# First turns reordered in a pipelined decoder layer, and one causal pass for both blocks

## The diff under test

- The first high and low part of x are made before the first weights are rounded. The queue loads xT of sequence 0 first, and its x and context later.
- The products for M and Mc come ahead of the first scores and the first retrieval on TensorE. They stood after the first output projection. Eight warm-up passes now stand ahead of the first weight products; the nine ahead of the first qkv step and the nine ahead of the first scores are gone, or one is left.
- The mask tiles are filled on GpSimd after the first low part of x (before: after that of the context). The low parts of w1 and w2 are cut up over the context steps of sequences 1, 2 and 3.
- The lags of GpSimd are all smaller by 3, with the order kept. The largest lag of all engines falls from 9 to 6, and the loop is entered after 8 turns (before: 12).
- In the causal scores of the second softmax, the mask is added to both query blocks by one pass of 256 columns (before: two of 128).

```diff
@@ -44,8 +44,8 @@
     "gpsimd": [
-        ("cpv", 7), ("ln5", 8), ("ln3", 7), ("out1", 5), ("pv", 6), ("xs", 4), ("w1", 7), ("ln4", 7),
-        ("ln2", 6), ("sc", 4), ("x2sum", 7), ("y1", 9), ("cx", 4),
+        ("cpv", 4), ("ln5", 5), ("ln3", 4), ("out1", 2), ("pv", 3), ("xs", 1), ("w1", 4), ("ln4", 4),
+        ("ln2", 3), ("sc", 1), ("x2sum", 4), ("y1", 6), ("cx", 1),
@@ -230,7 +230,7 @@
         REST = {n: i + 1 for i, n in enumerate(("qkv_lo", "o_lo", "o_lo2", "M_lo", "Wcv_lo", "v_lo", "W1_lo", "rw_lo"))}
-        FFN_REST = {n: i + 1 for i, n in enumerate(("w1_lo", "w2_lo"))}
+        FFN_REST = {"w1_lo": 4, "w2_lo": 8}
@@ -307,19 +307,20 @@
                     fetch(coef[:, :, n * CH:(n + 1) * CH], rows(w), "attn")
-                load(0, 0)
+                sp.dma_start(xT_sb[0][:, :, :], xT[0].rearrange("(k p) t -> p k t", p=P)).then_inc(s_xT[0], 16)
...
+                fetch(b1_rest, fb1.rearrange("(c m) -> c m", m=P), "b1")
...
                 sp.dma_start(mirror, hankel).then_inc(made["pow_dma"], 16)
-                fetch(b1_rest, fb1.rearrange("(c m) -> c m", m=P), "b1")
...
                 fetch(raw["d"][:, :, :], rows(WckT), "Mc")
+                sp.dma_start(ctx_sb[0][:, :, :], ctxT[0].rearrange("(k p) t -> p k t", p=P)).then_inc(s_ctx[0], 16)
+                sp.dma_start(x_sb[0][:, :, :], x[0].rearrange("(t p) e -> p t e", p=P)).then_inc(s_x[0], 16)
@@ -383,14 +384,30 @@
             pool.tensor_copy(power_of[:, :], power_step[:, :]).then_inc(made["power_of"], 1)
+            pool.memset(ident[:, :], 0.0).then_inc(made["ident"], 1)
+            pool.wait_ge(made["ident"], 1)
+            pool.affine_select(out=ident[:, :], in_=ident[:, :], compare_op=ALU.not_equal, fill=1.0, base=0,
+                               pattern=[[-1, P]], channel_multiplier=1).then_inc(made["ident"], 1)
+            pool.wait_ge(made["ident"], 2)
+            pool.tensor_copy(ident_r[:, :], ident[:, :]).then_inc(made["ident"], 1)
+            def blocks(c):
+                ex = expand[c * P // TC:c * P // TC + NBLK, :, :]
+                pool.wait_ge(made["expand"], 3 * c + 1)
+                pool.memset(ex.bitcast(F32), -BIG).then_inc(made["expand"], 1)
+                pool.wait_ge(made["expand"], 3 * c + 2)
+                pool.affine_select(out=ex, in_=ex.bitcast(F32), compare_op=ALU.is_ge, fill=0.0, base=0,
+                                   pattern=[[P, FC], [1, P]], channel_multiplier=-BLK).then_inc(made["expand"], 1)
+                pool.wait_ge(made["expand"], 3 * c + 3)
+                pool.affine_select(out=ex, in_=ex.bitcast(F32), compare_op=ALU.is_ge, fill=0.0, base=BLK - 1,
+                                   pattern=[[-P, FC], [-1, P]], channel_multiplier=BLK).then_inc(made["expand"], 1)
+            pool.memset(expand[:, :, :].bitcast(F32), 0.0).then_inc(made["expand"], 1)
...
             pool.tensor_tensor(scal[:, 4:5], scal[:, 2:3], scal[:, 3:4], ALU.pow).then_inc(made["decay"], 1)
-            pool.memset(ident[:, :], 0.0).then_inc(made["ident"], 1)
-            pool.wait_ge(made["ident"], 1)
-            pool.affine_select(out=ident[:, :], in_=ident[:, :], compare_op=ALU.not_equal, fill=1.0, base=0,
-                               pattern=[[-1, P]], channel_multiplier=1).then_inc(made["ident"], 1)
@@ -405,26 +422,16 @@
             pool.memset(causal_r[:, :].bitcast(F32), 0.0).then_inc(made["ident"], 1)
-            pool.wait_ge(made["ident"], 4)
+            pool.wait_ge(made["ident"], 5)
...
                                base=0, pattern=[[-1, P]], channel_multiplier=1).then_inc(made["ident"], 1)
-            pool.tensor_copy(ident_r[:, :], ident[:, :]).then_inc(made["ident"], 1)
+            pool.wait_ge(made["ident"], 6)
...
-                pool.memset(expand[:, :, :].bitcast(F32), 0.0).then_inc(made["expand"], 1)
-                for c in range(TC):
-                    ex = expand[c * P // TC:c * P // TC + NBLK, :, :]
-                    pool.wait_ge(made["expand"], 3 * c + 1)
-                    pool.memset(ex.bitcast(F32), -BIG).then_inc(made["expand"], 1)
-                    pool.wait_ge(made["expand"], 3 * c + 2)
-                    pool.affine_select(out=ex, in_=ex.bitcast(F32), compare_op=ALU.is_ge, fill=0.0, base=0,
-                                       pattern=[[P, FC], [1, P]], channel_multiplier=-BLK).then_inc(made["expand"], 1)
-                    pool.wait_ge(made["expand"], 3 * c + 3)
-                    pool.affine_select(out=ex, in_=ex.bitcast(F32), compare_op=ALU.is_ge, fill=0.0, base=BLK - 1,
-                                       pattern=[[-P, FC], [-1, P]], channel_multiplier=BLK).then_inc(made["expand"], 1)
+                for c in range(TC):
+                    blocks(c)
@@ -453,6 +460,8 @@
                     .then_inc(s["xl"], 1)
+                if isinstance(b, int) and b == 0:
+                    mask_tiles()
@@ -465,21 +474,19 @@
                     .then_inc(s["ctxl"], 1)
-                if isinstance(b, int) and b == 0:
-                    mask_tiles()
-                if isinstance(b, int) and b == 1:
+                if isinstance(b, int) and b in (1, 2):
                     pool.wait_ge(made["rounded"], ROUNDED["w1_hi"])
-                    for k in range(KC):
-                        for part in (slice(0, FF // 2), slice(FF // 2, FF)):
-                            t = pool.tensor_tensor(w1_lo[:, k, part], raw_w1[:, k, part],
-                                                   w1_hi[:, k, part].bitcast(F32), ALU.subtract)
-                    t.then_inc(made["ffn_rest"], 1)
-                if isinstance(b, int) and b == 2:
+                    k = 2 - b
+                    for part in (slice(FF // 2, FF), slice(0, FF // 2)):
+                        pool.tensor_tensor(w1_lo[:, k, part], raw_w1[:, k, part],
+                                           w1_hi[:, k, part].bitcast(F32), ALU.subtract)\
+                            .then_inc(made["ffn_rest"], 1)
+                if isinstance(b, int) and b in (2, 3):
                     pool.wait_ge(made["rounded"], ROUNDED["w2_hi"])
-                    for k in range(0, FC, 2):
-                        t = pool.tensor_tensor(w2_lo[:, k:k + 2, :], raw_w2[:, k:k + 2, :],
-                                               w2_hi[:, k:k + 2, :].bitcast(F32), ALU.subtract)
-                    t.then_inc(made["ffn_rest"], 1)
+                    for k in (4 * b - 8, 4 * b - 6):
+                        pool.tensor_tensor(w2_lo[:, k:k + 2, :], raw_w2[:, k:k + 2, :],
+                                           w2_hi[:, k:k + 2, :].bitcast(F32), ALU.subtract)\
+                            .then_inc(made["ffn_rest"], 1)
@@ -502,8 +509,6 @@
-                ready(pool, b, ("ffn_rest", FFN_REST["w2_lo"]))
@@ -556,6 +561,8 @@
+            pe.wait_ge(made["ident"], 3)
+            spin(0, {0: 8})
@@ -564,13 +571,15 @@
-            def weights():
+            def keys_weight():
...
+            def context_weight():
@@ -583,8 +592,7 @@
             def qkv(b, par):
-                ready(pe, b, ("ident", 6))
-                spin(b, {0: 9})
+                spin(b, {0: 1})
@@ -603,7 +611,9 @@
             def sc(b, par):
-                spin(b, {0: 9, 1: 2})
+                if isinstance(b, int) and b == 0:
+                    keys_weight()
+                spin(b, {1: 2})
@@ -611,6 +621,8 @@
             def ret_(b, par):
+                if isinstance(b, int) and b == 0:
+                    context_weight()
@@ -627,8 +639,6 @@
                 mm.then_inc(s["out1_mm"], 1)
-                if isinstance(b, int) and b == 0:
-                    weights()
@@ -679,18 +689,19 @@
             def s_(b, par):
+                ready(pe, b, ("ident", 6))
...
                     pe.matmul(pB[:, 256:384], G_lo[:, k, 0:P], x1T_hi[:, k, 0:P], start=False, stop=False)
-                pe.matmul(pB[:, 256:384], ident_r[:, :], causal_r[:, :], start=False, stop=True)
...
                     terms += split(G_hi[:, k, P:S], G_lo[:, k, P:S], x1T_hi[:, k, :], x1T_lo[:, k, :])
-                for n, (lhs, rhs) in enumerate(terms):
-                    pe.matmul(pB[:, 0:256], lhs, rhs, start=(n == 0), stop=False)
-                pe.matmul(pB[:, P:256], ident_r[:, :], causal_r[:, :], start=False, stop=True).then_inc(s["s_mm"], 1)
+                for lhs, rhs in terms:
+                    pe.matmul(pB[:, 0:256], lhs, rhs, start=False, stop=False)
+                pe.matmul(pB[:, P:384], ident_r[:, :], causal_r[:, :].unsqueeze(1).broadcast_to([P, 2, P]),
+                          start=False, stop=True).then_inc(s["s_mm"], 1)
@@ -840,16 +851,18 @@
-            act.wait_ge(made["products"], PRODUCTS["qkv_w"])
-            act.activation(qkv_w[:, :, 0:3 * CH], pA[:, 0:6 * CH].rearrange("p (k n) -> p k n", k=KC), ACT.Copy)\
-                .then_inc(done, 1)
-            act.activation(work[:, 3, 0:6 * CH], pA[:, 0:6 * CH], ACT.Copy).then_inc(done, 1)
-            act.wait_ge(made["products"], PRODUCTS["o_w"])
```

(29 more changed lines are left out.)

## What the kernel has to compute

```python
x = layernorm(x + decayed_linear_attention(x))      # 64 channels
x = layernorm(x + xattn_block(x, ctx_1024))
x = layernorm(x + block_ffn(x))                     # 1024 hidden, 4 of 16 blocks kept for each token
return x

def decayed_linear_attention(x):
    q, k, v = x @ q_w, x @ k_w, x @ v_w             # q_w = basis @ q_coeffs.T, and so on
    scores = (q @ k.T) * decay ** max(s - t - 1, 0) * (s > t)
    return (scores @ v) @ o_w * out_scale

def xattn_block(x, context):                        # context: 120 rows
    a = softmax(causal(x Wq (x Wk).T / sqrt(d))) @ (x Wv) + x
    h = gamma * norm(a) + beta
    c = softmax(h Wcq (context Wck).T / sqrt(d)) @ (context Wcv) + h
    h = gamma * norm(c) + beta
    f = relu(h @ W1 + b1)
    return relu(gamma * norm(f + h) + beta)

def block_ffn(x):
    keep = top 4 of 16 of softmax(x @ router_w.T + router_b)
    h = relu(where(keep, x @ w1.T + b1, 0))
    return h @ w2.T + b2
```

## Where the time went without the edit

| what | value |
|---|---|
| time, median of 3 (lowest to highest) | 988.54 us (988.36 to 989.17) |
| profiled execution, its own time | 989.48 us |
| its span | 987.7 us |
| TensorE busy (share of the span) | 948.6 us (96%) |
| VectorE, ScalarE, GpSimd busy | 754.6, 629.6, 659.2 us (76, 64, 67%) |
| share of TensorE in the chain that ended last | 87% |
| first weight products, eight passes of 192 columns | 7.77 to 10.69 us |
| product for Mc, eight passes of 256 columns | 29.37 to 31.26 us |

### One profiled run, no edit

The page is one execution under the profiler, slowest core; times in us unless marked ns, Lnnn a source line. Parts: engine busy times, 40 slices in busy tenths (PEclk is TensorE's granted clock), DMA queues, the critical chain, the costliest instruction groups (busy, mean ns, idle before and its releaser), DMA issues.

```text
span 987.7 us, 23413 instructions
## 1 busy us (share of the span) xinstructions
PE 948.6 (96%) x7925; PEld 933.3 (94%) x7925; DVE 754.6 (76%) x2134; ACT 629.6 (64%) x1584; POOL 659.2 (67%) x1161
## 2 busy tenths in 40 slices
PE   5987999999999999999999999999999999999896
PEld 4776999999999999999999999999999999999786
DVE  2667888878887787788788778888877888788652
ACT  2656766666667666667676676767666666765542
POOL 3578767666766776677667766766776676676651
PEclk9999999999999999999999999999999999999999
DMA  6310001111110011111001111110011111000000
GB/s 182 106 54 28 28 8 32 38 38 39 38 38 23 18 37 37 37 37 37 21 16 37 37 37 37 37 33 14 26 37 37 37 37 37 11 1 12 12 23 22
DMA packets 41378, 34.91 MB, mean 35 GB/s; under 512 B 12744, under 2 KB 41072, under 8 KB 41328
## 3 DMA queue, kind: packets, MB, share of 16 engines
q1 hardware_dynamic: 41328, 34.27, 11.3%
HBM read 25.85 MB, written 8.39 MB: 35 GB/s over the span
## 4 chain that ended last, share of the span: by engine, by line
PE 87%; ACT 2%; POOL 2%; DVE 2%; issue 1%; ACTq 0%; POOLq 0%; DVEq 0%
PE pH L821 18%; PE pH L803 18%; PE pV L540 9%; PE pB L540 7%; PE pC L540 5%; PE pD L540 5%; PE pA L540 5%; PE pH L806 3%; PE pB L692 2%; PE pC L651 1%; PE pD L651 1%; PE pE L651 1%; PE pA L599 1%; ACT work L1002 1%; PE pB L651 1%; PE pE L774 1%
## 5 line engine op out<-in xcount | busy, mean ns | idle before, releaser
L447 POOL TENSOR_TENSOR work<-work,g_row 128x512 f32<-128x512 f32 x96 | 123.4, 1285 | 175.8 <-ACT work L1002 175.8
L1002 ACT ACTIVATE work<-work,small 128x256 f32<-128x256 f32 x320 | 171.3, 598 | 24.2 <-POOL small L444 23.0
L803 PE MATMUL pH<-x2T_hi,w_hi 128*128 128x256 f32 x512 | 149.9, 293 | 2.2 <-DVE work L1276 1.5
L1110 DVE BATCH_NORM_STATS2 st<-work 128x6 f32<-128x256 f32 x384 | 144.7, 419 | 6.6
L821 PE MATMUL pH<-w_hi,hid_hi 128*128 128x256 f32 x512 | 145.3, 284 | 0.0
L440 POOL TENSOR_TENSOR small<-small,half 128x2 f32<-128x2 f32 x192 | 134.8, 702 | 15.0
L803 PE MATMUL pH<-x2T_lo,w_hi 128*128 128x256 f32 x512 | 144.1, 281 | 0.0
L803 PE MATMUL pH<-x2T_hi,w_lo 128*128 128x256 f32 x512 | 144.0, 281 | 0.0
L821 PE MATMUL pH<-w_lo,hid_hi 128*128 128x256 f32 x512 | 142.8, 279 | 0.0
L821 PE MATMUL pH<-w_hi,hid_lo 128*128 128x256 f32 x512 | 142.8, 279 | 0.0
L803 PEld LDWEIGHTS pH<-x2T_hi,w_hi 128*128 128x128 f32 x512 | 97.1, 190 | 3.0 <-issue 2.8
(11 more groups left out here) (237 smaller groups left out, 3136.2 us busy)
## 6 DMA issues: line engine op xcount, KB each, us to landing
x_sb<-in_x SPq DMA_DIRECT2D x32, 256.0 KB, 2.8
xT_sb<-in_xT SPq DMA_DIRECT2D x32, 256.0 KB, 3.0
out<-work SPq DMA_DIRECT2D x32, 256.0 KB, 2.3
ctx_sb<-in_ctxT SPq DMA_DIRECT2D x32, 120.0 KB, 2.1
work<-in_w1T SPq DMA_DIRECT2D x1, 1024.0 KB, 8.3
work<-in_w2T SPq DMA_DIRECT2D x1, 1024.0 KB, 10.8
work<-in_basisT SPq DMA_DIRECT2D x1, 256.0 KB, 3.9
work<-in_WqT SPq DMA_DIRECT2D x1, 256.0 KB, 4.3
```

Source lines behind the costliest of these rows:

```text
L447: pool.tensor_tensor(zg[:, :, :], z[:, :, :], each(g_row), ALU.mult).then_inc(s_g, 1)
L803: pe.matmul(pH[f % 2][:, cols(n, S)], lhs, rhs, start=(m == 0), stop=False)
L1002: a = act.activation(dst[:, c, :], src[:, c, :], ACT.Identity, scale=rstd[k][:, c:c + 1], bias=shift[k][:, c:c + 1])
L1110: t = dve.bn_stats(st[k][:, c, :], src[:, c, :])
```

## Expected

The prediction took TensorE's list of work to bound the kernel from turn 5 on, so only the fill and fewer matmul passes could help. Its terms, 8.6 + 2 + 1.4 = 12.0 us, gave 976.5 us, range 972 to 982.

## Timing with the edit

Run time went down by 0.9%.

| what | before | after |
|---|---|---|
| time, median (lowest to highest) | 988.45 us (987.53 to 989.17, 4 runs) | 979.51 us (978.16 to 980.75, 4 runs) |
| profiled execution, its own time | 989.48 us | 980.48 us |
| its span | 987.7 us | 978.7 us |

The ratio is 0.991 with a 95% interval of 0.9891 to 0.9928: the kernel is 8.9 us faster. The prediction was 976.5 us.

The account below looks back on a forecast made before the run.

Parts of the forecast that it names:

- 8.6 us in the fill of the pipeline: First turns, up to the first transposes: 4.4 us at the first q/k/v product plus some 4.2 us before the first norm's output.
- 2 us from cutting up the low parts of the FFN weights: GpSimd, early turns: the 5.33 us block and its twin, claimed on the chain, spread over three turns; gain 2 us.
- 1.4 us from one causal pass less per turn: Steady state: one 128-column mask pass less in 32 turns, 0.05 us each, at most 1.6 us; taken as 1.4.
- 4.2 us: First norm, statistics to output: wait for GpSimd mask tiles and ScalarE weight rounding, beyond about 1.5 us of small GpSimd steps.
- 4.4 us at the first q/k/v product: Fill: x rounded before the weights makes the wait that for the low weights, 3.4 us, plus 1 us from warm-up passes.
- the 1 us for warm-up passes: First weight products: eight warm-up passes ahead should make them run faster, taken as 1 us.
- The doubts that the forecast named: Transfers and mask tiles before v's first low part hold the fill, two loop passes cost 1 us each: 991 us; slower 0.02.

## Looking back

### Why the time came out inside the range, with its terms off in both directions

The forecast was 976.5 us: 8.6 us in the fill of the pipeline, 2 us from cutting up the low parts of the FFN weights, and 1.4 us from one causal pass less per turn. Measured were 979.51 us against 988.45, 8.9 us less. In the two traces the lead (how much earlier the same VectorE step of a sequence starts) is 5.4 us after the fill, gets nothing from the cutting, grows by 3.8 us in the steady state, and loses 0.2 us in the drain. So the fill brought 3.2 us less than forecast and the cutting 2 us less, and the steady state brought 2.4 us more. That these partly cancel is luck.

**The main cause is the shorter fill.** TensorE is busy all the time from about 120 us on, so a lead gained before that stays to the end. The larger part of the lead is the rounding of weights that left the front of the first norm. Before, ScalarE waited for the products M and Mc, which stood behind the first output projection; the norm's statistics were ready at 28.40 us and its output began at 34.15. After, it is 25.99 and 28.65 us: 3.1 us of this gap are gone. With the two products behind the output projection again and nine warm-up passes in their place, the norm's factors were ready at 30.02 us and its output began at 33.84, behind the rounding; the gap was 5.42 us instead of 2.66, and the kernel took 982.11 us (980.02 to 984.41). This mechanism was right. The forecast also named the mask fills on GpSimd, and they can hold the norm too: with them put back behind the first context, and the rounding left early, the gap was 3.86 us. The forecast said 4.2 us, since it took the norm's four small GpSimd steps at 1.5 us. They do take that alone (28.50 to 30.02 us with the products put back), but in the changed kernel they took 2.5 us, beside low-part steps of VectorE (0.55 and 1.03 us for the first two, which take 0.19 and 0.70 us alone). Part of the gap before may be the clock: the product for M took 3.21 us there at a granted clock of 0.50, against 1.97 us at full clock, so by an estimate up to 1.2 us. No run separates this.

**The step that failed in the fill: 4.4 us at the first q/k/v product.** Measured 1.97 us (15.82 to 13.85). The chain was as described: x is ready early and the low weights release the product (read from the traces; no run puts the order of the roundings back). But the mask fills that the change moved into this stretch of GpSimd run beside the VectorE steps that make those low weights, and the four steps took 2.41 us instead of 0.76. With the fills on an eighth of their columns, the steps took 0.86 us, the product began at 12.34 us, and the kernel took 977.30 us. The forecast had looked for a cost of the fills only in GpSimd's own order. The cost depends on the execution, though: in the run with the old lags of GpSimd the fills were whole, but the first weight products began 0.63 us earlier and the four steps met only a memset; they took 0.76 us, the product began at 11.97 us, and the kernel took 977.74 us. So the fills cost about 1.6 us at this product where the steps meet the long selects, and nothing in the two executions with whole fills in which they do not (0.76 and 0.88 us for the four steps); a cost on the total is not shown, since 977.74 and 977.30 us are the same within their spread.

The other miss in that term is the 1 us for warm-up passes: the first eight products took 2.93 us after and 2.92 us before. In six profiled executions with these passes the products took 1.57 us once and 2.93 us five times. So they mostly bring nothing, and whether they brought the 1.4 us of the one is not shown.

**2 us for cutting up the FFN low parts: nothing.** The 5.33 us block lay in GpSimd's time, not on the chain: behind it GpSimd was idle for 1.25 us until the next statistics of VectorE came, and 0.99 us behind the second block. The trace of the kernel before has both waits, and the forecast did not look at the row behind the block. With the blocks put back into the changed kernel the time was 978.21 us, no slower.

**1.4 us for the causal pass: mis-sized by half.** It was priced by the 0.05 us from the start of the narrow pass to the start of the next. The pass behind that one then needs 0.18 us, so the two cost 0.23. Five passes of this stretch, three of them of 128 columns and two of 256, took 0.60 us, 0.12 us each, and one pass less gives 0.11 us per turn. The pass alone, in the kernel before, made the lead grow by 2.95 us over 27 turns, and the kernel took 984.42 us. The Trainium skill, page "TensorE: Matmul & The Clock Gate", section "LDWEIGHTS (loading the stationary operand)", says that the load's time follows the 128 columns of the stationary operand, P / 1.2 ns. That would be an estimate of 107 ns for every pass here, whatever the width of the moving operand. In this trace a single load lasts 0.19 us, but loads overlap, and their spacing of 0.12 us is near the estimate. The forecast took the gain only from TensorE's full turns, and that was right: in the first turns the lead did not grow.

The doubts that the forecast named did not come true. GpSimd was idle for 0.95 us before the first low part of v, so the mask fills did not hold it, and two more passes through the loop cost nothing that shows: with the old lags, and so the old entry into the loop, the lead grew by 3.98 us in the steady state, against 3.84.

**What stays open.** In the steady state the lead grows by 3.84 us, 0.9 us more than the pass alone gives. It lies in the loop: the lead grows by 0.56 us between sequences 11 and 13, where the loop of the kernel before begins and where the pass gives 0.22, and then by 0.15 us per turn instead of 0.11. At the first step of its loop the kernel before starts the next products 0.72 us after the start of the four transposes ahead of them, where 0.43 us is usual; the kernel with the pass alone does too, and the kernel after has no such gap. It is not the lags of GpSimd or the turn in which the loop is entered, as the run with the old lags shows. Whether it is the place of the code in memory was not tried.

How the total divides to better than about 2 us is also open, since the clock and the landing of the first transfers differ from one execution to the next. The granted clock goes along with the wait of TensorE for the first q/k/v product: in the two traces with a wait of 1.26 and 1.66 us there (the changed kernel, and the one with the weight products put back) it fell to 0.50 within 1.5 us after the wait, and in the four with a wait of 0.43 us or less it stayed full up to 30 us. These four have a lead 1.0 to 2.3 us larger at sequence 1 than the changed kernel. Whether the wait makes the clock fall was not tried. The mask fills put behind the first context gave a median of 981.42 us, although the trace of that kernel shows a fill that is 1 us shorter.

### What to carry to other kernels

When work is moved into another engine's wait, look at what runs beside it on other engines and whether the two hold each other up, not only at the order in its own queue. Compare traces of several executions before a cost in the first turns is put down to the change: here the same fills cost 1.6 us or nothing. Price a matmul pass by the spacing over several passes, not by the distance of two starts. Before a long block counts as a cost, look at the next row of its engine: an idle time behind it, ended by another engine, says that it is free.

### What the runs showed of the hardware

A VectorE step on SBUF tiles and a GpSimd instruction can hold each other up. The 128x64 subtraction took 0.23 us alone and 0.98 and 1.10 us beside a select of 1.09 and 1.16 us, and it ended within 0.1 us of the select's end each time. It goes both ways: GpSimd's 128x2 power took 0.70 us alone and 1.03 us beside a VectorE subtraction. But not every overlap costs: in the kernel before, the power at 30.66 us and a 128x512 subtraction at 30.68 us took 0.71 us each, as they do alone (0.70 and 0.69). Nor does a memset slow the subtraction: where the FFN low parts were made in blocks, the same 128x64 subtraction took 0.21 us while a GpSimd memset of 0.94 us ran. The 8x128 cast of the kernel after, which takes 0.21 us alone, took 0.88 us beside a memset (13.71 us). The rows with the memset:

```profile
10.27 0.94 POOL L398 MEMSET expand<- 16x1024 f32 x1
...
10.53 0.21 DVE L1066 TENSOR_TENSOR qkv_w<-work,qkv_w 128x64 fp32r<-128x64 f32 x1
```

The Trainium skill, page "SBUF — State Buffer", section "Who interferes with whom", puts it so: VectorE's second port pair is GpSimd's only one and is locked for a whole instruction; a VectorE instruction with two SBUF inputs contends with a GpSimd instruction that reads SBUF but not with one that only writes, and a copy or cast can contend in its two-port modes. The rows of the 128x64 subtraction and of the cast agree with it; the power and the subtraction at 30.66 us do not show the lock.

TensorE's granted clock fell to 0.50, its lower level of 1.2 GHz, for some microseconds within the first 30 us in some executions and not in others. In the kernel before, it fell during a wait of TensorE of about 2 us; in the kernel after, while TensorE was at work, 1.4 us after a wait of 1.26 us had ended. In the kernel after, the product for M, eight passes, took 3.45 us in such a stretch; with short mask fills, at full clock, it took 1.97 us. The drop stood at 22 to 29 us in the kernel before, at 15 to 19 us in the one after, and nowhere in the first 30 us of the kernel whose mask fills were short. The granted clock can also read 1.00 where the passes run at the lower rate: the eight first warm-up passes of 512 columns took 3.78 us at 2.31 us, and eight such passes took 2.02 us at 23.96 us.
